# Attention and feed-forward layer on 8 cores: the cast of the feed-forward input moves from VectorE into a GpSimd transfer

### Which function is being tuned?

```python
# attention: xn = layernorm(x); Q, K, V, windowed softmax, output projection
x = _layernorm(x + _L0_attn_ref(x, ...), axis=-1)        # the kernel's r2
# feed-forward, weights are int32 codes minus a zero point, times a scale
def _qlinear(x, wq, scale):
    W = (wq.astype(jnp.float32) - ZERO_POINT) * scale[:, None]
    return jnp.einsum('bsd,hd->bsh', x, W)
gate = jax.nn.silu(_qlinear(x, wq_gate, s_gate))         # HID = 5632
up = _qlinear(x, wq_up, s_up)
y = _qlinear(gate * up, wq_down, s_down)
x = _layernorm(x + y, axis=-1)
```

### What does the change do?

In the prologue GpSimd now issues a transfer from r2sp (f32) straight into n2p (bf16), and the load into r2t, the DVE cast and their waits are gone. The new load waits until the transposes of tile ti-2 have been done, and in the second pass, for the first tile, for the last output store and the last DVE work of the pass before. The first transpose of the second pass waits in addition for the last down product. Loads of r2t for the final layer norm now wait for the layer norm of two tiles earlier, across passes; the gate and up weight loads no longer wait for the last DVE copy of the prologue. The new semaphores are declared beside the others.

```diff
@@ -792,32 +793,21 @@
             xn2h = sba(pxs, "xn2ht%d" % p, [128, ND * 1024], BF16)
             prb = ExitStack()
             n2p = sba(prb, "n2pt%d" % p, [128, 2 * D], BF16)
-            t_r2ld = {}
             t_n2p = {}
             t_xb2 = {}
             for ti in range(8):
                 tt = p * 8 + ti
                 buf = ti % 2
 
-                def f(sync, p=p, ti=ti, tt=tt, buf=buf):
-                    wt(sync, t_n2p.get(ti - 2))
-                    if p > 0 and ti < 2:
-                        wt(sync, t_ln3.get((p - 1, 6 + ti)))
-                    s_r2l[buf].inc(sync.dma_start(out=r2t[:, buf * D:(buf + 1) * D],
+                def f(pool, p=p, ti=ti, tt=tt, buf=buf):
+                    wt(pool, t_xb2.get(ti - 2))
+                    if p > 0 and ti == 0:
+                        wt(pool, t_outst[(p - 1, 7)])
+                        wt(pool, t_down_ev[p - 1])
+                    s_n2l[buf].inc(pool.dma_start(out=n2p[:, buf * D:(buf + 1) * D],
                                                   in_=r2_dram[tt * 128:(tt + 1) * 128, :]), 16)
-                blk.sync(f)
-                t_r2ld[ti] = s_r2l[buf].tok
-
-                def f(dve, p=p, ti=ti, buf=buf):
-                    wt(dve, t_r2ld[ti])
-                    wt(dve, t_xb2.get(ti - 2))
-                    if p > 0 and ti == 0:
-                        wt(dve, t_outst[(p - 1, 7)])
-                        wt(dve, t_down_ev[p - 1])
-                    s_dve.inc(dve.tensor_copy(n2p[:, buf * D:(buf + 1) * D],
-                                              r2t[:, buf * D:(buf + 1) * D]))
-                blk.vector(f)
-                t_n2p[ti] = s_dve.tok
+                blk.gpsimd(f)
+                t_n2p[ti] = s_n2l[buf].tok
 
                 for c in range(ND):
                     bank = trb4[c % 2]
@@ -827,6 +817,7 @@
                             wt(t, t_n2p[ti])
                             if p > 0 and ti == 0:
                                 wt(t, t_down_ev[p - 1])
+                                wt(t, t_dpe.get((p - 1, 3)))
                         wt(t, bank.freed)
                         ins = t.transpose(bank.p[:, 0:128],
                                           n2p[:, buf * D + c * 128:buf * D + (c + 1) * 128],
@@ -845,7 +836,6 @@
                     blk.vector(f)
                 t_xb2[ti] = s_pe.tok
 
-            t_reb = s_dve.tok
             t_xb2_all = s_pe.tok
             t_xn2 = s_dve.tok
             prb.close()
@@ -902,7 +892,6 @@
                     prev = t_gu.get((p, hb - 2)) or t_gu.get((p - 1, NHB - 2 + hb))
                     wt(pool, prev)
                     if hb < 2:
-                        wt(pool, t_reb)
                         wt(pool, t_xb2_all)
                     s_wg[j].inc(pool.dma_start(out=wgT[:, j * D:(j + 1) * D], in_=wg_in[hb]), 16)
                     s_wg[j].inc(pool.dma_start(out=wuT[:, j * D:(j + 1) * D], in_=wu_in[hb]), 16)
@@ -1095,7 +1084,7 @@
                     src = v2_dram[p, :, ti].rearrange("e p k -> p e k")
                     dstv = v2a[:, 0:1536].rearrange("p (e k) -> p e k", e=3)
                     s_v2l.inc(sync.dma_start(out=dstv, in_=src), 16)
-                    wt(sync, t_ln3.get((p, ti - 2)) or t_reb)
+                    wt(sync, t_ln3.get((p, ti - 2)) or t_ln3.get((p - 1, 6 + ti)))
                     s_r2l[buf].inc(sync.dma_start(out=r2t[:, buf * D:(buf + 1) * D],
                                                   in_=r2_dram[tt * 128:(tt + 1) * 128, :]), 16)
                 blk.sync(f)
```

More of the change, by code:

```diff
@@ L113, in build_nc @@
     s_r2l = [Sem(nc, "s_r2l0"), Sem(nc, "s_r2l1")]
+    s_n2l = [Sem(nc, "s_n2l0"), Sem(nc, "s_n2l1")]
     s_xb2 = [Sem(nc, "s_xb2a"), Sem(nc, "s_xb2b")]
@@ L120, in build_nc @@
     all_sems = [s_pe, s_dve, s_act, s_c0, s_cg, s_cgx, s_wqk, s_wv, s_r2s,
-                s_v2l, s_out] + s_x + s_xb1 + s_ao + s_wo + s_aot + s_xr +         s_r2l + s_xb2 + s_wg + s_wd + s_v2s
+                s_v2l, s_out] + s_x + s_xb1 + s_ao + s_wo + s_aot + s_xr +         s_r2l + s_n2l + s_xb2 + s_wg + s_wd + s_v2s
     from contextlib import ExitStack
```

### What does the profiler show before the change?

One profiled execution on the slowest core, in us unless ns is written; L12 is line 12 of the kernel. 1 busy time (PEld: TensorE's weight loads), 2 busy tenths in 40 slices (PEclk: granted clock), 3 DMA queues, 4 the chain that ended last, 5 costly groups with the idle time before them and its releaser, 6 DMA issues.

```text
span 5275.5 us, 44903 instructions; the slowest of 8 cores (5247.8 to 5275.5 us)
## 1 busy us (share of the span) xinstructions
PE 3800.3 (72%) x15892; PEld 1455.1 (28%) x16200; DVE 1397.3 (26%) x2096; ACT 385.0 (7%) x647; POOL 303.3 (6%) x577
## 2 busy tenths in 40 slices
PE   2298988988984708089999966661299999866650
PEld 1133333332321303033333322220133333322220
DVE  6624434344342232421111100003411111100003
ACT  0012111122121000000000000000000000000000
POOL 0000000000000000000000011110000000011110
PEclk9999999998996859589999999995599999999995
DMA  2202102011014553433333233343333333233433
GB/s 79 76 15 40 23 15 39 13 22 34 13 24 81 106 145 80 143 72 64 64 64 64 50 39 59 59 72 116 119 66 66 65 66 64 36 59 59 70 55 144
DMA packets 210604, 335.24 MB, mean 64 GB/s; under 512 B 112452, under 2 KB 157509, under 8 KB 196565
## 3 DMA queue, kind: packets, MB, share of 16 engines
q0 software_dynamic: 82400, 180.46, 21.3%
q1 hardware_dynamic: 127990, 151.90, 8.9%
HBM read 458.20 MB, written 54.53 MB: 97 GB/s over the span
## 4 chain that ended last, share of the span: by engine, by line
PE 62%; DMA 17%; DVE 11%; issue 6%; ACT 1%; DVEq 1%; another core or an unknown queue 0%; SPq 0%; ACTq 0%; POOLq 0%; POOL 0%
PE p_gu L925 24%; DMA wdTt<-wd 9%; PE p_sc L454 4%; PE p_wo L708 4%; PE p_sc L466 4%; PE p_sc L502 4%; PE p_gu L1040 4%; DVE statst L292 2%; DMA xrest<-x 2%; PE p_gu L928 2%; DMA r2tt<-r2sp 2%; PE p_srow L1178 2%; PE p_pv L1176 2%; PE p_sc L548 2%; DVE xnfmt L358 2%
## 5 line engine op out<-in xcount | busy, mean ns | idle before, releaser
L925 PE MATMUL p_gu<-xn2ht,wgTt 128*128 128x512 bf16 x2740 | 633.2, 381 | 14.9 <-DVE rowLt L887 8.5
L1040 PE MATMUL p_gu<-wdTt,hmidt 128*128 128x512 bf16 x1376 | 375.1, 393 | 371.2 <-DMA wdTt<-wd 302.3
L925 PE MATMUL p_gu<-xn2ht,wuTt 128*128 128x512 bf16 x2766 | 635.8, 380 | 2.6
L958 DVE TENSOR_SCALAR gust<-p_gu,sutt 128x512 f32<-128x512 f32 x176 | 132.1, 751 | 1175.9 <-PE p_gu L930 1175.9
L708 PE MATMUL p_wo<-woTt,aott 128*128 128x512 bf16 x1004 | 229.8, 390 | 216.3 <-DMA aott<-aosp 179.3
L925 PEld LDWEIGHTS p_gu<-xn2ht,wgTt 128*128 128x128 bf16 x2816 | 262.1, 98 | 376.1 <-issue 87.2
L925 PEld LDWEIGHTS p_gu<-xn2ht,wuTt 128*128 128x128 bf16 x2816 | 261.2, 98 | 365.5 <-issue 74.7
L831 PE MATMUL p_tr<-identt,n2pt 128*128 128x128 bf16 x256 | 65.6, 265 | 359.8 <-DVE n2pt L817 323.7
L1040 PEld LDWEIGHTS p_gu<-wdTt,hmidt 128*128 128x128 bf16 x1408 | 119.1, 99 | 614.6 <-issue 534.7
L567 ACT ACTIVATE p_sbt<-p_sc 128x512 bf16<-128x512 f32 x352 | 203.4, 596 | 1021.6 <-PE p_sc L551 1004.2
L1028 POOL DMA_DIRECT2D wdTt<-wd x352 | 186.1, 529 | 991.1 <-PE p_x L1040 884.5
(11 more groups left out here) (125 smaller groups left out, 3186.2 us busy)
## 6 DMA issues: line engine op xcount, KB each, us to landing
wgTt<-wg POOLq DMA_DIRECT2D x88, 512.0 KB, 5.9
wuTt<-wu POOLq DMA_DIRECT2D x88, 512.0 KB, 7.9
wdTt<-wd POOLq DMA_DIRECT2D x352, 128.0 KB, 2.8
r2tt<-r2sp SPq DMA_DIRECT2D x32, 1024.0 KB, 6.6
xtilet<-x SPq DMA_DIRECT2D x16, 1024.0 KB, 4.9
aott<-aosp SPq DMA_DIRECT2D x32, 512.0 KB, 4.1
woTt<-wo POOLq DMA_DIRECT2D x8, 2048.0 KB, 29.9
xrest<-x SPq DMA_DIRECT2D x16, 1024.0 KB, 7.0
```

The costliest lines, as they stand in the source:

```text
L925: t.matmul(bank.p[:, :], wsl[:, j * D + dc * 128:j * D + (dc + 1) * 128], xn2h[:, dc * 1024 + tc * 512:dc * 1024 + (tc + 1) * 512], start= ...
L958: ins = dve.tensor_scalar(gus[:, 512:1024], bu.p[:, :], sut[:, hb:hb + 1], None, ALU.mult)
L1040: ins = t.matmul(pd_banks[ti].p[:, :], hmid[:, hb * 1024 + ti * 128:hb * 1024 + (ti + 1) * 128], wdT[:, j * 512:(j + 1) * 512], start=(hb ...
```

### How fast was the old version?

| | |
|---|---|
| Time, median of 3 runs | 5322.86 us (5272.27 to 5575.79) |
| Profiled execution, its own time | 5277.06 us |
| Its span, slowest of 8 cores | 5275.5 us |
| Spans of the cores | 5247.8 to 5275.5 us |
| PE busy | 3800.3 us (72%) |
| DVE busy | 1397.3 us (26%) |
| POOL busy | 303.3 us (6%) |
| L831 transposes, busy / waited for the cast n2pt of L817 | 65.6 us / 323.7 us, 16 times |

### Did it help?

Faster: a run takes 0.5% less time than it did.

| | before | changed |
|---|---|---|
| Time, median (lowest to highest) | 5290.45 us (5266.82 to 5719.06, 20 runs) | 5268.82 us (5250.8 to 5564.17, 18 runs) |
| Ratio, changed to before | | 0.995, 95% interval 0.993 to 0.9969 |
| Spans of cores 4 to 7 in the profiled execution | 5247.8 to 5269.1 us | 5225.9 to 5244.1 us |
| The two prologues, together | 152.5 us | 129.5 us |

The kernel is 0.5% faster: 0.005 x 5290 = 26 us, interval 16 to 37 us. The forecast was 5262 us, and "within 2%" with a chance of 0.98. Some executions of both kernels show a lower granted clock on one half of the cores or on both and take 5330 to 5720 us; the medians in the table include them, the ratio leaves them out, and as the profiled execution of the changed kernel is one of them (0.870 on cores 0 to 3, 0.898 on core 4), all its rows are from core 4 and its means from cores 4 to 7.

A forecast was written before the change was run, and what follows sets the result against it. DVE was taken to set the pace in the two transposing stretches: 20 us saved over 14 pitches, less 1 us at the starts, 19 us at most or some 14, from 5272 to 5277 us. Predicted 5262 us, range 5238 to 5320.

The forecast's parts named there:

- DVE sets the pace: In the two transposing stretches, DVE casts r2 and empties two PSUM banks sixteen times per tile, with TensorE waiting for it.
- pitch: Time from one 128-row tile to the next in the transposing stretches: forecast to fall from 8.2 to 6.8 us.
- halving the bytes written or freeing SyncE's queue: Rival theory in the ScalarE cast experiment: these bring the gain, so pitch stays near 8 us, ratio near 1.000; no chance given.
- L: Landing time of GpSimd's converting tile transfer with semaphores, taken as 7 us from weight loads with a 5.9 us median.
- T: Time for one tile's sixteen transposes between TensorE and DVE: 16 x 0.405 = 6.5 us.
- averaging rule: With two tile buffers, two tiles cost T + L if L is above T: pitch (6.5 + 7) / 2 = 6.8 us.
- way to the other side: Slow GpSimd transfers, L = 11.9 us in every tile: pitch 9.2 us, starts 5 us later each, time about 5298 us.
- late loads: If a part of the tile loads is late, the saving is some 14 us instead of 19 us at most.
- second start: Second half's first tile load waits for the output store: 11.2 us against 10.6, a loss of about 1 us.
- first start: First half's first tile: load of 5.65 us and cast of 1.24 us give way to one load of about 7 us.
- base: Undisturbed time of the kernel before the change, 5272 to 5277 us, from which the saving was subtracted.
- earlier weight loads: Weight loads behind the transposes were said to have their slack as before, with no saving booked.

### Why was the prediction right, and which terms were mis-sized?

**The main cause.** Before the matrix products of each feed-forward pass, 8 tiles of 128 rows are cast to bf16 and transposed. DVE (VectorE) did both the cast (1.23 us) and the emptying of sixteen PSUM blocks, in one stream in order, so the cast was paid in full, with 0.3 to 0.4 us of hand-offs. The forecast said that DVE sets the pace. It does so through its place in the round trip with TensorE (0.81 us for two blocks) and not by being busy all the time: after the change it is busy for 28.7 of 53.5 us. Taking the cast out of DVE's stream took the pitch of a tile from 8.2 to 6.7 us. The two stretches together went from 152.5 to 129.5 us, 23 us of the 26 us (16 to 37) that the ratio 0.995 stands for; the remaining 3 us are inside the interval. Two kernels show that it is the cast: with the cast moved to ScalarE and everything else as before, the stretches took 132.0 us and the ratio was 0.9953; with the changed kernel given a useless DVE cast per tile, they took 147.5 us and the ratio was 0.9998.

**Which unit brings the bf16 tile hardly matters.** By GpSimd's converting transfer or by a plain load and a ScalarE cast, the pitch was 6.5 to 6.9 us on core 4. The idea that halving the bytes written or freeing SyncE's queue brought the gain fell with that.

**L and T: two errors that nearly cancelled.** The forecast took L = 7 us for the landing of GpSimd's transfer with its semaphores, from weight loads that landed in 5.9 us in the median. The tile's transfer landed in 5.1 us in the median (5.0 to 7.0), some 5.8 us with the hand-offs. The 5.9 us came from core 2, the slowest in it: the same weight loads had medians of 5.2 to 5.9 us on the eight cores, and 5.2 us on core 4. So L stayed below the 6.5 us of transposing; a transfer is then hidden, and averaging (6.5 + 7) / 2 = 6.8 us does not apply. T was undersized in turn: the transposes took 6.7 us per tile, not 6.5, since now and then an instruction came 0.2 to 0.4 us late ("issue" in the chain). By luck the pitch came out as forecast, 6.8 us against 6.7 us measured; 1.4 us less per pitch forecast, 10.8 / 7 = 1.5 us measured (64.4 and 53.6 us from the first transpose to the column sums).

**The averaging rule itself was right.** With every tile fetched twice, L became 8.8 us (9.5 us with hand-offs) and the pitch 8.0 us where the rule gives 7.75 (8.1) us; the whole gain was gone (154.1 us in the stretches). This is also the forecast's way to the other side, slow GpSimd transfers. The danger was real: the changed kernel's margin is 6.7 - 5.8 = 0.9 us. On core 4 one of the twelve later transfers overran it, landed after 6.5 us and cost some 0.6 us. The forecast had set aside 5 us for late loads.

**The starts.** The forecast called the second start a loss of 1 us, as the load now waits for the output store: 4.2 + 7 = 11.2 us against 10.6. Measured on core 4 from the end of the layer norm to the first transpose: 9.8 against 10.1 us. The wait was there (3.86 us), but a load without the store beside it took 4.96 us, and one beside it 7.87 us. The first start gained 0.9 us (10.2 against 11.1 us), so both together gained 1.2 us where a loss was booked.

**The sum.** On core 4 it came to 14 x 1.54 + 1.2 = 22.8 us, where the forecast had 19 us at most, and 14 us if loads came late. The late loads and the starts are the terms that were mis-sized most. The predicted 5262 us lies some 13 us under its base of 5272 to 5277 us. Over more runs the kernel before has a median of 5290 us and the changed one 5269 us: the base was some 15 us too low and the saving some 9 us too small. That these two offset each other to within 7 us is luck; that the saving would be small and come from the pitch was not.

**The changed waits.** The forecast gave the earlier weight loads nothing. With the waits alone changed the stretches took 152.2 us against 152.5 us, as forecast: the first gate product starts 14 us after the transposes, when the row sums are done, and the gate weights land 5 to 6 us after issue in the median.

### What carries over to other kernels?

When an engine that works in order both prepares a tile and drains it, the preparation costs its full time per tile plus its hand-offs; look for an idle engine or queue to take it. With two buffers a load is free as long as its landing time with hand-offs, L, is below the work T on the other buffer, and the pitch is (T + L) / 2 above that. So measure L on the core that is followed (one median differed by 0.7 us between cores here) and look at its spread too, since a single late landing is paid. A gain of 15% in a stretch that is 3% of the kernel is half a per cent.

### What did the runs show of the hardware?

A GpSimd-issued transfer is held by a DVE cast from f32 to bf16 in SBUF that starts with it: the issue took 1.33 us instead of 0.53 us and the landing 5.9 us instead of 5.1 us, while the cast itself kept its 1.23 us. The issue ended at 2244.29 us, 0.12 us after the cast. The Trainium skill, SBUF — State Buffer, section "Who interferes with whom", says that a DVE cast in a 2-port mode and GpSimd shut each other out, for the whole of the instruction that came first. This trace agrees in that the issue did not end before the cast had, though it grew by 0.8 us and not by the whole 1.23 us; in which mode the cast ran no row shows. DVE's copies out of PSUM did not hold it: among 128 of them the issues of the changed kernel took 0.53 us each.

A 1 MB load by SyncE's queue took 7.87 us beside the 1 MB output store and 4.77 us without a store beside it, while GpSimd's load of the same rows after the store took 4.96 us; waiting for the store (3.86 us) cost 9.8 us in all to the first transpose against 10.1 us.
